# Four-head graph attention on one core: the last weighting put ahead of the third head's output, and two PSUM pairs exchanged between turned h1 and the fourth head

## The chip, the cores and the metric

One core of a Trainium2 chip runs the whole program. The metric is the time of the program on the device in microseconds; lower is better. TensorE (PE), VectorE (DVE), ScalarE (ACT), GpSimd (POOL) and the DMA queue of SyncE (SP) each run their own list of instructions in order, and semaphores are all that ties the lists together.

## The reference, cut to what matters

Sixteen graphs (B) of 1024 nodes (N) with 256 features (D), two attention layers one after the other:

```
# layer 0: the softmax over adjacency-masked scores, then a weighted sum
h = relu(layernorm(x))
e = leaky_relu(einsum('bid,bjd->bij', h * a_0, h), 0.2)   # where adj == 1
x = x + einsum('bij,bjd->bid', softmax(e), h)
# layer 1: four heads of 64
h1 = relu(layernorm(x))
hw = einsum('bnd,hde->bhne', h1, W)
w = leaky_relu(e_src[i] + e_dst[j], 0.01)   # by the type of the edge, -1e9 where adj == 0
out = relu(softmax(w) @ hw + bias) + hw
x = x + layernorm_of_each_head(out) * gamma + beta
```

The kernel has a fast path for inputs of this kind (`plain_path`, the subject here) and a general one, which isn't run for them.

## The kernel before, in words

The graphs go through a software pipeline. A pass g works on three graphs: layer 0 of graph g, layer 1 of graph g-1, and the end of layer 1 of graph g-2. There are 18 passes; 0, 16 and 17 are partly empty. Passes 0, 1 and 14 to 17 are written out, passes 2 to 13 are a loop whose body holds two passes, so that a taken branch of each engine stands behind passes 3, 5, 7, 9 and 11. The order inside a pass is written by hand for each engine (`one_pass` in each engine's block).

A pass on PE begins with the second half of the turning (transposing) of h1 (`turn_h1(g-1, 1)`, L766). Then come eight blocks of scores (`scores`, L721 and L727), with the projection of h1 by W (L776) and small turns between them. After that come the 32 units of layer 1 (`unit`, L813). A unit is one head and one block of 128 source nodes: PE multiplies the weighted mask `qs` with `hb` and adds into `n_ps`, four matmuls in the trace. Between units stand the eight sums of layer 0 (`sum0`, L755), the turning of each head's result (`turn_head`, L827), the turning of the next graph's h (`turn_h`, L704, at unit 24), and, ahead of unit 31, the first half of the turning of h1 (`turn_h1(g, 0)`, at TURN1_AT = 31).

DVE makes the operand of each unit (`weigh`, L1153, called by `units(first, last)`). Four buffers `qs` form a ring, so weigh u waits until unit u-4 is done. Among the weighings DVE does, near the end of a pass, four times two instructions of `scale_hT` (L1058, L1059), which read the turned h of the next graph out of `e_ps[0]` and `e_ps[1]`. The output of a head is `head(g, h)` (L1159 to L1173): it takes numerator and denominator out of PSUM, divides (signal `head_done`), adds, and takes statistics. Heads 0 to 2 have it inside the pass, the fourth head (h = 3) has it at the beginning of the next pass. ACT copies PSUM to SBUF: `copy_h1T` (L943) the two halves of turned h1, `copy_head` (L970) a head's sums to `nT`, `copy_hw` (L950) the projection; `norm1` (L886 into f_ub) makes h1.

PSUM is four pairs of banks: `e_ps[0]`, `e_ps[1]`, `om_ps`, `n_ps`. Which of them a step writes is fixed by the tuples `head_in` and `h1T_in`. The times of PSUM's reuse are kept by waits written by hand (`need(engine, semaphore, count)`).

Of the kernel before, what the change touches and what calls it, by code (L numbers as in the profile page):

```python
# [19 lines left out]
C = D // P  # L20
K0 = 4
H, E, T1 = 4, 64, 5
# [529 lines left out]
def need(eng, signal, value):  # L552

    if not isinstance(value, int) or value > 0:
        eng.wait_ge(signal, value)


def plain_path(nc, k, ins, out, flag):
# [11 lines left out]
    with ExitStack() as ctx:  # L570
# [53 lines left out]
        e_ps = [pb(f"e{i}_ps", [P, 2, 512]) for i in range(2)]  # L624
        om_ps = pb("om_ps", [P, 2, 512])
# [2 lines left out]
        o_ps = (om_ps[:, 0, :], om_ps[:, 1, :])  # L628
        u_turned = om_ps[0:3 * H, 1, :].bitcast(BF16)
        spread_in = (n_ps, om_ps, om_ps, om_ps)  # L630
        h1T_in = om_ps
        ends_turned, tops_all = n_ps[0:2 * H, 0, 0:P], n_ps[:, 1, 0:2 * H]
        low_turned, low_all = e_ps[0][0:1, 0, 0:P], e_ps[0][:, 1, 0:1]
        head_in = (e_ps[1], e_ps[0], om_ps, e_ps[1])
        num = lambda h: head_in[h][:, :, 0:4 * (E + 1)].rearrange("p a (r e) -> p a r e", r=4)

        S = {n: ctx.enter_context(nc.semaphore("f_" + n)) for n in (

            "x_in adj_in first0_in first1_in first2_in first3_in out_stored "

            "e_ready o_ready hT_psum h1T_psum pj_ready ut_psum ub_psum unit_done head_psum ends_psum tops_psum low_psum lows_psum "

            "pos_ready h_hi_ready pT_ready p_ready h0_ready h1_ready hT_ready h1T_ready hw_ready ex_ready ut_ready ub_ready nT_ready mt_ready "

            "t_ready one_ready pT_lo_ready h_lo_ready low_ready low1_ready bias_ready x1_ready x1_step ln1_step st0_ready st1_ready "
# [49 lines left out]
        def _(pe):  # L695
# [8 lines left out]
                    last = pe.transpose(e_ps[c][:, r // 4, (r % 4) * P:(r % 4 + 1) * P], hf[:, r, c * P:(c + 1) * P], ident[:])  # L704
                last.then_inc(S["hT_psum"], 1)

            def scores(g, r, do2):
                n = g * R + r
                e = e_ps[r % 2]
                if r == 0:  # L710
                    need(pe, S["hT_ready"], (g + 1) * 2 * C)
                    need(pe, S["ahT_ready"], (g + 1) * 2 * C)
                if r == 1 and do2:
                    need(pe, S["head_done"], (g - 1) * H)
                if r >= 2:
                    need(pe, S["t_ready"], n - 1)
                for half_ in range(2):
                    cols = slice(half_ * 512, (half_ + 1) * 512)
                    for c in range(C):
                        for i, (a, b) in enumerate(PRODUCTS):  # L720
                            pe.matmul(e[:, half_, :], ahT[a][:, c, r * P:(r + 1) * P], hT[b][:, c, cols],  # L721
                                      start=(c == 0 and i == 0), stop=False)
                    if half_ == 0:
                        need(pe, S["off_ready"], n + 1)

                    for kk in range(4):
                        last = pe.matmul(e[:, half_, kk * P:(kk + 1) * P], off[:, half_ * 4 + kk, r * P:(r + 1) * P], identb[:],  # L727
                                         start=False, stop=(kk == 3))
                last.then_inc(S["e_ready"], 1)
# [26 lines left out]
                                         start=(a == 0 and b == 0 and j == 0), stop=(a == 1 and j == R - 1))  # L756
                last.then_inc(S["o_ready"], 1)

            def turn_h1(g, c):
                if c == 0:  # L760
                    need(pe, S["h1_ready"], g + 1)
                    need(pe, S["head_done"], (g - 1) * H + 3)
                else:
                    need(pe, S["h1T_ready"], g * C + 1)
                for r in range(R):
                    last = pe.transpose(h1T_in[:, r // 4, (r % 4) * P:(r % 4 + 1) * P], h1[:, r, c * P:(c + 1) * P], ident[:])  # L766
                last.then_inc(S["h1T_psum"], 1)

            def project(g):
                need(pe, S["h1T_ready"], g * C + C)  # L770
                need(pe, S["nT_ready"], g * H)
                for r in range(R):
                    if r >= 2:
                        need(pe, S["hw_ready"], g * R + r - 1)
                    for c in range(C):
                        last = pe.matmul(n_ps[:, r % 2, 0:WF], h1T[:, c, r * P:(r + 1) * P], wf[:, c, :],  # L776
                                         start=(c == 0), stop=(c == C - 1))
                    last.then_inc(S["pj_ready"], 1)
# [25 lines left out]
            def unit(g, u):  # L804
                h, j = u // R, u % R
                need(pe, S["q_ready"], g * UNITS + u + 1)
                if u == 0:
                    need(pe, S["hb_ready"], g + 1)
                    need(pe, S["ub_ready"], g * H + 1)
                if j == 0:  # L810
                    need(pe, S["nT_ready"], g * H + h)
                for half_ in range(2):
                    last = pe.matmul(n_ps[0:E + 1, half_, :], hb[:, j, h, :], qs[u % Q_RING][:, half_ * 512:(half_ + 1) * 512],  # L813
                                     start=(j == 0), stop=(j == R - 1))
                last.then_inc(S["unit_done"], 1)

            def turn_head(g, h, tiles):
                need(pe, S["nT_ready"], g * H + h + 1)
                if h == 0:
                    need(pe, S["t_ready"], tiles)  # L820
                    need(pe, S["head_done"], g * H)
                if h == 1:
                    need(pe, S["bias_ready"], tiles // R if isinstance(tiles, int) else g + 2)
                if h == 2:
                    need(pe, S["x1_ready"], tiles)
                for i in range(R):
                    last = pe.transpose(num(h)[:, i // 4, i % 4, :], nT[:, i * P:(i + 1) * P], ident[0:E + 1, 0:E + 1])  # L827
                last.then_inc(S["head_psum"], 1)

            def one_pass(g, p, do0, do1, do2, more):  # L830
                tiles = (g + 1) * R if do0 else B * R

                def units(first, last):
                    for u in range(first, last):
                        unit(g - 1, u)
                if do1:
                    turn_h1(g - 1, 1)
                for r in range(R):
                    if do0:
                        scores(g, r, do2)  # L840
                    if do2 and r == 0:
                        turn_head(g - 2, H - 1, tiles)
                    if do1:
                        if r == 0:
                            project(g - 1)
                        if r == 1:
                            turn_ends(g - 1)
                        if r == 2:
                            spread_tops(g - 1)
                        if r == 3:  # L850
                            turn_u(g - 1)
                        if r == 4:
                            spread_u(g - 1, 0)
                            spread_u(g - 1, 1)
                        if r == 5:
                            spread_u(g - 1, 2)
                            units(0, 2)
                        if r == 6:
                            spread_u(g - 1, 3)
                            units(2, EARLY)  # L860
                for u in range(EARLY, UNITS):
                    if do0 and u == 6:
                        turn_low(g)
                    if do0 and u == 7:
                        spread_low(g)
                    if do0 and u in SUM_AT:
                        sum0(g, SUM_AT.index(u), do1)
                    if do1 and u in HEAD_AT:
                        turn_head(g - 1, HEAD_AT.index(u), tiles)
                    if more and u == TURN_AT:  # L870
                        turn_h(g + 1, 0)
                        turn_h(g + 1, 1)
                    if do0 and u == TURN1_AT:
                        turn_h1(g, 0)
                    if do1:
                        unit(g - 1, u)
            turn_h(0, 0)
            turn_h(0, 1)
            passes(pe, one_pass)

        @block.scalar
# [140 lines left out]
        def _(dve):  # L1022
# [205 lines left out]
            def one_pass(g, p, do0, do1, do2, more):  # L1228
                def units(first, last):
                    for u in range(first, last if do1 else first):  # L1230
                        weigh(g - 1, 1 - p, u)
# [85 lines left out]
                units(29, 30)  # L1317
                if more:
                    scale_hT(g + 1, 1, 1)
                units(30, 31)  # L1320
                if do1:
                    head(g - 1, 2)
                units(31, 32)
            stats_of_x(0, 0)
            shifted(0, mv0, rstd0, shift0, S["rstd0_ready"], S["sh0_ready"])
            for c in range(C):
# [86 lines left out]
```

## Time and profile before

| | us |
|---|---|
| median of 3 runs | 2143.51 (2143.34 to 2146.43) |
| the profiled execution, its own time | 2140.86 |
| its span, first to last instruction | 2138.9 |
| PE busy | 1992.8 (93%) |
| DVE busy | 1757.4 (82%) |
| ACT busy | 989.6 (46%) |
| POOL busy | 392.0 (18%) |

PE is busy for most of the span, and DVE is not far from it. The granted clock of TensorE was 0.985 in the mean. A pass in the middle takes some 126 to 129 us. What matters for a change of order is therefore where within a pass one of the two engines stands and waits for the other.

### The profile page before, as it was taken

The page shows a single profiled execution, that of the slowest core. Times are in us where ns is not written, and L with a number is a line of the kernel's source. Part 1 is how long each engine was busy: PE and PEld are TensorE (multiplying, and loading weights), DVE is VectorE, ACT ScalarE, POOL GpSimd, SP SyncE. Part 2 cuts the span into 40 slices and gives each one's busy share as a digit, 9 for nine tenths or more (in the row PEclk, how much of TensorE's full clock was granted, in tenths as well). Part 3 has the DMA queues.
Part 4 walks back from the last instruction along what each step waited for, and adds up shares of the span by engine and source line. Part 5 has one row for each costly group of instructions (what it writes and reads, how often), then busy time and mean ns, then how long its engine had stood idle before and what let it go on. Part 6 is the DMA issues. An engine that isn't in the chain of part 4 may idle for free.

```text
span 2138.9 us, 27609 instructions
## 1 busy us (share of the span) xinstructions
PE 1992.8 (93%) x9613; PEld 1198.7 (56%) x9613; DVE 1757.4 (82%) x3346; ACT 989.6 (46%) x1265; POOL 392.0 (18%) x290
## 2 busy tenths in 40 slices
PE   4889999999999999999999999999999999999984
PEld 3765555665556556555565555566555555655521
DVE  2558889797988979798897978979798897979785
ACT  1654454544545445454545445454454544545310
POOL 2111202222021221202222120222201122120101
PEclk9999999999999999999999999999999999999987
DMA  4211112021111202121030211202111120200000
GB/s 113 71 48 50 30 58 62 21 89 31 60 40 40 79 21 79 30 69 42 20 99 21 69 31 50 69 20 89 31 60 40 38 81 21 79 10 21 1 20 20
DMA packets 168788, 102.89 MB, mean 48 GB/s; under 512 B 4799, under 2 KB 168642, under 8 KB 168642
## 3 DMA queue, kind: packets, MB, share of 16 engines
q1 hardware_dynamic: 168576, 100.94, 15.5%
q8 instruction: 90, 1.47, 0.3%
q14 instruction: 56, 0.46, 0.1%
q10 hardware_dynamic: 66, 0.01, 0.0%
HBM read 84.17 MB, written 16.78 MB: 47 GB/s over the span
## 4 chain that ended last, share of the span: by engine, by line
DVE 50%; PE 27%; issue 14%; ACT 2%; DMA 2%; POOL 2%; DVEq 1%; SPq 0%; POOLq 0%; ACTq 0%
DVE f_qs L1153 22%; PE f_e_ps L721 11%; PE f_n_ps L813 7%; PE f_n_ps L776 4%; DVE f_ahT_pT_lo L1090 3%; DVE f_xs L1097 2%; DVE f_ahT_pT_hi L1090 2%; DVE f_hst L1173 2%; DMA f_adj<-in_adj 2%; DVE f_y L1170 2%; DVE f_y L1166 2%; DVE f_stats L1050 2%; PE f_e_ps L727 2%; DVE f_hT_hs_lo L1058 2%; DVE f_ahT_pT_lo L1059 1%
## 5 line engine op out<-in xcount | busy, mean ns | idle before, releaser
L813 PE MATMUL f_n_ps<-f_qs,f_hb 128*65 128x512 f32 x2048 | 933.0, 596 | 30.2 <-DVE f_qs L1153 25.2
L1153 DVE SCALAR_TENSOR_TENSOR f_qs<-f_ub,f_V,f_mT 128x1024 f32<-128x1024 f32 x512 | 669.6, 1324 | 9.7 <-PE f_n_ps L813 7.5
L813 PEld LDWEIGHTS f_n_ps<-f_qs,f_hb 128*65 128x65 f32 x2048 | 267.0, 138 | 499.3 <-issue 433.0
L919 ACT ACTIVATE f_T<-f_e_ps 128x1024 f32<-128x1024 f32 x128 | 131.0, 1024 | 280.0 <-PE f_e_ps L727 280.0
L1065 DVE CUSTOM_DVE_ANT_0 f_T<-f_e_ps,f_T 128x1024 f32<-128x1024 f32 x128 | 156.2, 1221 | 113.6 <-issue 61.8
L721 PE MATMUL f_e_ps<-f_hT_hs_hi,f_ahT_pT_hi 128*128 128x512 f32 x512 | 236.3, 462 | 5.0 <-DVE f_ahT_pT_lo L1059 5.0
L1355 POOL TENSOR_TENSOR f_hrstd<-f_hvar,half 128x32 f32<-128x32 f32 x16 | 118.4, 7402 | 467.1 <-DVE f_hvar L1188 467.1
L721 PE MATMUL f_e_ps<-f_hT_hs_lo,f_ahT_pT_hi 128*128 128x512 f32 x512 | 201.8, 394 | 0.0
L721 PE MATMUL f_e_ps<-f_hT_hs_hi,f_ahT_pT_lo 128*128 128x512 f32 x512 | 201.6, 394 | 0.0
L1364 POOL TENSOR_SCALAR f_off<-f_adj 128x1024 bf16<-128x1024 uint32 x120 | 151.5, 1263 | 191.5 <-DMA f_adj<-in_adj 155.3
L1351 POOL TENSOR_TENSOR f_idle_p<-one 128x1 f32<-128x1 f32 x96 | 41.3, 430 | 780.7 <-DMA f_adj<-in_adj 780.7
L970 ACT ACTIVATE f_nT<-f_n_ps 65x1024 f32<-65x1024 f32 x64 | 65.1, 1017 | 256.7 <-PE f_n_ps L813 256.7
L755 PE MATMUL f_om_ps<-f_hT_hs_hi,f_ahT_pT_hi 128*128 128x258 f32 x1024 | 166.2, 305 | 7.9 <-ACT f_ahT_pT_hi L936 6.7
L755 PE MATMUL f_om_ps<-f_hT_hs_hi,f_ahT_pT_lo 128*128 128x258 f32 x1024 | 169.7, 308 | 2.2 <-DVE f_ahT_pT_lo L1090 2.1
L936 ACT ACTIVATE f_ahT_pT_lo<-f_T,f_small 128x1024 fp32r<-128x1024 f32 x64 | 73.3, 1146 | 201.5 <-PE f_om_ps L755 201.5
L755 PEld LDWEIGHTS f_om_ps<-f_hT_hs_hi,f_ahT_pT_hi 128*128 128x128 f32 x1024 | 135.7, 191 | 48.1 <-issue 43.6
L755 PEld LDWEIGHTS f_om_ps<-f_hT_hs_hi,f_ahT_pT_lo 128*128 128x128 f32 x1024 | 136.4, 190 | 35.6 <-issue 31.8
L937 ACT ACTIVATE f_T<-f_T,f_small 128x1024 f32<-128x1024 f32 x128 | 145.3, 1135 | 0.0
L925 ACT ACTIVATE f_mT<-f_T,one 128x1024 uint8<-128x1024 f32 x128 | 144.8, 1143 | 0.3 <-DVE f_nm L1065 0.3
L936 ACT ACTIVATE f_ahT_pT_hi<-f_T,f_small 128x1024 fp32r<-128x1024 f32 x64 | 73.3, 1146 | 129.9 <-PE f_om_ps L755 92.4
L776 PE MATMUL f_n_ps<-wf,f_ub 128*128 128x264 f32 x512 | 121.5, 391 | 9.2 <-ACT f_hw L950 8.9
L1355 POOL TENSOR_TENSOR f_rstd<-f_var,half 128x8 f32<-128x8 f32 x32 | 69.0, 2157 | 279.2 <-DVE f_var L1039 279.1
(142 smaller groups left out, 2632.1 us busy)
## 6 DMA issues: line engine op xcount, KB each, us to landing
f_adj<-in_adj SPq DMA_DIRECT2D x120, 512.0 KB, 3.8
f_xs<-in_x SPq DMA_DIRECT2D x16, 1024.0 KB, 5.7
out<-f_y SPq DMA_DIRECT2D x16, 1024.0 KB, 4.5
f_qs<-in_adj SPq DMA_DIRECT2D x8, 512.0 KB, 6.1
wa<-in_L_gnn_W SPq DMA_DIRECT2D x4, 64.0 KB, 2.2
aT<-in_L_gnn_a SPq DMA_DIRECT2D x4, 1.0 KB, 2.2
attn_rows<-in_L_gnn_a_src ACTq DMA_DIRECT2D x1, 5.0 KB
attn_rows<-in_L_gnn_a_dst ACTq DMA_DIRECT2D x1, 5.0 KB
```

What stands on the lines that cost most here:

```text
L721: pe.matmul(e[:, half_, :], ahT[a][:, c, r * P:(r + 1) * P], hT[b][:, c, cols], start=(c == 0 and i == 0), stop=False)
L755: last = pe.matmul(o_ps[i % 2][:, 0:width], pT[i % 2][a][:, j, :], hs[b][:, j, 0:width], start=(a == 0 and b == 0 and j == 0), stop=(a == ...
L776: last = pe.matmul(n_ps[:, r % 2, 0:WF], h1T[:, c, r * P:(r + 1) * P], wf[:, c, :], start=(c == 0), stop=(c == C - 1))
L813: last = pe.matmul(n_ps[0:E + 1, half_, :], hb[:, j, h, :], qs[u % Q_RING][:, half_ * 512:(half_ + 1) * 512], start=(j == 0), stop=(j == R ...
L919: act.activation(T[:, r, :], flat(e_ps[r % 2][:]), ACT.Relu, scale=4.0).then_inc(S["pos_ready"], 1)
L925: act.activation(mT[p][:, j, :], T[:, j, :], ACT.Identity, bias=one[:], scale=-EDGE).then_inc(S["mt_ready"], 1)
L936: act.activation(pT[i % 2][0], t, ACT.Exp, bias=bias, scale=-1.0).then_inc(S["pT_ready"], 1)
L937: act.activation(t, t, ACT.Exp, bias=bias, scale=-1.0).then_inc(S["p_ready"], 1)
L1065: dve.tensor_tensor_reduce(T[:, r, :], flat(e_ps[r % 2][:]), T[:, r, :], -SLOPE0, 3.0e38, ALU.add, ALU.min, nm[:, r:r + 1]).then_inc(S["t_ ...
L1153: dve.scalar_tensor_tensor(qs[u % Q_RING][:], ub[h], V[:, j, h:h + 1], mT[p][:, j, :], ALU.max, ALU.mult)\
L1355: pool.tensor_tensor(out_[:], ve[:], half[:, 0:n], ALU.pow).then_inc(ready, 1)
L1364: pool.tensor_scalar(off[:, :, j * P:(j + 1) * P], source, BIG, -BIG, ALU.mult, ALU.add).then_inc(S["off_ready"], 1)
```

## The change

Three things are exchanged. First, on DVE the last weighting of a pass (u = 31) goes ahead of the output of the third head (`head(g - 1, 2)`), where it stood behind it. Second, h1 is turned into `e_ps[1]` instead of `om_ps`. Third, the fourth head is turned into `om_ps`, where the third head was turned too, instead of `e_ps[1]`. The waits on PE follow the new owners: the first half of turned h1 waits for the scaled h of the next graph (`ahT_ready`, the last reader of `e_ps[1]`) instead of for the third head's output; the second block of scores waits for the copies of turned h1 instead of for the fourth head's output; and the turning of the fourth head waits for the third head's output.

```
-        h1T_in = om_ps
+        h1T_in = e_ps[1]
...
-        head_in = (e_ps[1], e_ps[0], om_ps, e_ps[1])
+        head_in = (e_ps[1], e_ps[0], om_ps, om_ps)
...
-            def scores(g, r, do2):
+            def scores(g, r, do1):
...
-                if r == 1 and do2:
-                    need(pe, S["head_done"], (g - 1) * H)
+                if r == 1 and do1:
+                    need(pe, S["h1T_ready"], g * C)
...
-            def turn_h1(g, c):
+            def turn_h1(g, c, turned=0):
                 if c == 0:
                     need(pe, S["h1_ready"], g + 1)
-                    need(pe, S["head_done"], (g - 1) * H + 3)
+                    need(pe, S["ahT_ready"], turned * 2 * C)
...
+                if h == 3:
+                    need(pe, S["head_done"], g * H + 3)
...
-                        turn_h1(g, 0)
+                        turn_h1(g, 0, g + 2 if more else 0)
...
-                units(30, 31)
+                units(30, 32)
                 if do1:
                     head(g - 1, 2)
-                units(31, 32)
```

What stands in a row on DVE at the end of a pass in the loop, before (f_qs is the weighted mask, f_nsum to f_hst are a head's output, f_ahT_pT_lo is the last scaling of the next graph's h):

```order
L1059 SCALAR_TENSOR_TENSOR f_ahT_pT_lo<-f_e_ps,aT,f_ahT_pT_hi 128x512
L1153 SCALAR_TENSOR_TENSOR f_qs<-f_ub,f_V,f_mT 128x1024
L1159 TENSOR_SCALAR f_nsum<-f_om_ps 128x8
L1162 RECIPROCAL f_ninv<-f_nsum 128x8
L1166 TENSOR_TENSOR f_y<-f_om_ps,f_ninv 128x8x64
L1170 SCALAR_TENSOR_TENSOR f_y<-f_y,f_hw 128x8x64
L1173 BN_STATS f_hst<-f_y 128x6 x8
L1153 SCALAR_TENSOR_TENSOR f_qs<-f_ub,f_V,f_mT 128x1024
```

And with the change (line numbers are two higher there):

```order
L1061 SCALAR_TENSOR_TENSOR f_ahT_pT_lo<-f_e_ps,aT,f_ahT_pT_hi 128x512
L1155 SCALAR_TENSOR_TENSOR f_qs<-f_ub,f_V,f_mT 128x1024 x2
L1161 TENSOR_SCALAR f_nsum<-f_om_ps 128x8
L1164 RECIPROCAL f_ninv<-f_nsum 128x8
L1168 TENSOR_TENSOR f_y<-f_om_ps,f_ninv 128x8x64
L1172 SCALAR_TENSOR_TENSOR f_y<-f_y,f_hw 128x8x64
L1175 BN_STATS f_hst<-f_y 128x6 x8
```

The second weighting moved up past the twelve instructions of the head's output; nothing was added or taken away.

On PE, the end of one pass and the beginning of the next with the semaphores that are waited for, before (f_ub holds h1 there):

```order
L766 MATMUL f_om_ps<-ident,f_ub 128x128 [waits f_head_done,f_h1_ready]
L766 MATMUL f_om_ps<-ident,f_ub 128x128 x7
L555 REGISTER_ALU
L813 MATMUL f_n_ps<-f_qs,f_hb 65x512 [waits f_q_ready]
L813 MATMUL f_n_ps<-f_qs,f_hb 65x512
L555 ISA
L766 MATMUL f_om_ps<-ident,f_ub 128x128 [waits f_h1T_ready]
```

With the change:

```order
L555 ISA [waits f_h1_ready]
L766 MATMUL f_e_ps<-ident,f_ub 128x128 [waits f_ahT_ready]
L766 MATMUL f_e_ps<-ident,f_ub 128x128 x7
L555 REGISTER_ALU
L813 MATMUL f_n_ps<-f_qs,f_hb 65x512 [waits f_q_ready]
L813 MATMUL f_n_ps<-f_qs,f_hb 65x512
L555 REGISTER_ALU
L766 MATMUL f_e_ps<-ident,f_ub 128x128 [waits f_h1T_ready]
```

The order of the matmuls is as it was; the target of the turn and what it waits for have changed.

Still on PE, behind the first block of scores, where the fourth head is turned, before:

```order
L727 MATMUL f_e_ps<-identb,f_off 128x128 x4
L555 REGISTER_ALU
L827 MATMUL f_e_ps<-ident,f_nT 128x65 [waits f_nT_ready]
L827 MATMUL f_e_ps<-ident,f_nT 128x65 x7
L555 REGISTER_ALU
L776 MATMUL f_n_ps<-wf,f_ub 128x264 [waits f_nT_ready,f_h1T_ready]
```

With the change:

```order
L727 MATMUL f_e_ps<-identb,f_off 128x128 x4
L555 REGISTER_ALU
L829 MATMUL f_om_ps<-ident,f_nT 128x65 [waits f_head_done,f_nT_ready]
L829 MATMUL f_om_ps<-ident,f_nT 128x65 x7
L555 REGISTER_ALU
L776 MATMUL f_n_ps<-wf,f_ub 128x264 [waits f_nT_ready,f_h1T_ready]
```

The turn of the fourth head has a second wait, on `head_done`, and another target.

## Rows read from the trace of the kernel before

**Rows 1.** The page's part 1: busy us, share of span, instructions

```profile
PE 1992.8 (93%) x9613; PEld 1198.7 (56%) x9613; DVE 1757.4 (82%) x3346; ACT 989.6 (46%) x1265; POOL 392.0 (18%) x290
```

**Rows 2.** Waits of PE: us in total, times, longest us

```profile
PE f_n_ps L813 <- DVE f_qs L1153: 25.2, 28, 1.3
```

**Rows 3.** Timeline of DVE at a pass's end: start us, us, engine, line, [idle before]

```profile
1130.48 0.73 DVE L1059 SCALAR_TENSOR_TENSOR f_ahT_pT_lo<-f_e_ps,aT,f_ahT_pT_hi 128x512 fp32r<-128x512 f32 x1
1131.14 1.27 DVE L1153 SCALAR_TENSOR_TENSOR f_qs<-f_ub,f_V,f_mT 128x1024 f32<-128x1024 f32 x1
1132.34 0.15 DVE L1159 TENSOR_SCALAR f_nsum<-f_om_ps 128x8 f32<-128x8 f32 x1
...
1132.76 0.69 DVE L1166 TENSOR_TENSOR f_y<-f_om_ps,f_ninv 128x512 f32<-128x512 f32 x1
...
1135.23 1.26 DVE L1153 SCALAR_TENSOR_TENSOR f_qs<-f_ub,f_V,f_mT 128x1024 f32<-128x1024 f32 x1
1143.19 0.17 DVE L1159 TENSOR_SCALAR f_nsum<-f_e_ps 128x8 f32<-128x8 f32 x1 [6.69 <-PE f_e_ps L827]
```

**Rows 4.** Timeline of PE over the same end of a pass

```profile
1132.46 1.93 PE L813 MATMUL f_n_ps<-f_qs,f_hb 128*65 128x512 f32 x4 [0.52 <-DVE f_qs L1153]
1134.23 1.04 PE L766 MATMUL f_om_ps<-ident,f_ub 128*128 128x128 f32 x8
1136.56 1.93 PE L813 MATMUL f_n_ps<-f_qs,f_hb 128*65 128x512 f32 x4 [1.29 <-DVE f_qs L1153]
1138.32 1.04 PE L766 MATMUL f_om_ps<-ident,f_ub 128*128 128x128 f32 x8
1139.12 0.48 PE L721 MATMUL f_e_ps<-f_hT_hs_hi,f_ahT_pT_hi 128*128 128x512 f32 x1
```

**Rows 5.** Timeline of ACT over the same end of a pass

```profile
1135.30 1.02 ACT L943 ACTIVATE f_ub<-f_om_ps 128x1024 f32<-128x1024 f32 x1 [6.79 <-PE f_om_ps L766]
```

**Rows 6.** Timeline of PE at the end of pass 15

```profile
2020.20 1.04 PE L766 MATMUL f_om_ps<-ident,f_ub 128*128 128x128 f32 x8
2021.07 1.88 PE L813 MATMUL f_n_ps<-f_qs,f_hb 128*65 128x512 f32 x4
2022.79 1.04 PE L766 MATMUL f_om_ps<-ident,f_ub 128*128 128x128 f32 x8
```

**Rows 7.** Timeline of PE at a pass's end with the loop's taken branch

```profile
1007.66 1.93 PE L813 MATMUL f_n_ps<-f_qs,f_hb 128*65 128x512 f32 x4 [1.29 <-DVE f_qs L1153]
...
1011.53 1.09 PE L766 MATMUL f_om_ps<-ident,f_ub 128*128 128x128 f32 x8 [1.94 <-issue]
1012.38 0.48 PE L721 MATMUL f_e_ps<-f_hT_hs_hi,f_ahT_pT_hi 128*128 128x512 f32 x1
```

**Rows 8.** Timeline of DVE: weigh 30 of the passes before and after

```profile
1002.24 1.27 DVE L1153 SCALAR_TENSOR_TENSOR f_qs<-f_ub,f_V,f_mT 128x1024 f32<-128x1024 f32 x1
...
1257.45 1.27 DVE L1153 SCALAR_TENSOR_TENSOR f_qs<-f_ub,f_V,f_mT 128x1024 f32<-128x1024 f32 x1
```

**Rows 9.** Timeline of DVE at the last block of scores

```profile
1186.95 1.22 DVE L1065 CUSTOM_DVE_ANT_0 f_T<-f_e_ps,f_T 128x1024 f32<-128x1024 f32 x1 [2.05 <-issue]
```

**Rows 10.** Windows: stretch, us, busy PE, PEld, DVE, ACT, POOL, granted clock, DMA

```profile
1189.20:1257.40 68.20, 67.92 (x331) 39.96 (x330) 67.21 (x124) 32.87 (x44) 14.24 (x12) 1.00 0.25 78
```

**Rows 11.** Timeline of DVE and of ACT at the end of pass 0

```profile
120.23 0.74 DVE L1059 SCALAR_TENSOR_TENSOR f_ahT_pT_lo<-f_e_ps,aT,f_ahT_pT_hi 128x512 fp32r<-128x512 f32 x1
...
117.24 4.04 ACT L886 ACTIVATE f_ub<-f_xs,f_shift,f_rstd 128x256 f32<-128x256 f32 x8 [1.41 <-DVE f_shift L1044]
```

**Rows 12.** Groups by line: xcount, busy us, mean ns, idle before

```profile
L1144 DVE CAST f_parts<-f_argu 128x32 bf16<-128x32 f32 x16 | 8.0, 499 | 0.5
```

**Rows 13.** Timelines of DVE and of POOL within the scores of that pass

```profile
1160.89 0.18 DVE L1140 CAST f_parts<-f_argu 128x32 bf16<-128x32 f32 x1
...
1161.35 1.07 DVE L1144 CAST f_parts<-f_argu 128x32 bf16<-128x32 f32 x1
...
1161.34 1.04 POOL L1364 TENSOR_SCALAR f_off<-f_adj 128x1024 bf16<-128x1024 uint32 x1
```

More of the change, by code:

```diff
@@ L839, in one_pass @@
                     if do0:
-                        scores(g, r, do2)
+                        scores(g, r, do1)
                     if do2 and r == 0:
```

## The prediction, on record before the changed kernel ran

> **What bounds the kernel now.** I read the page's busy shares first: PE 93%, DVE 82% [rows 1]. With two engines that full, the question is where in a pass PE stands still, so the waits of PE come next. One row there belongs to the change: the matmuls of a unit waited for the weighted mask f_qs 28 times, 25.2 us in all, 1.3 us at the longest [rows 2]. The timelines of DVE and PE at the end of a pass show what these 28 are: two in each of 14 passes, the longer one ahead of unit 31 with 1.29 us, the shorter one ahead of unit 30 with 0.52 us [rows 4]; 14 x (1.29 + 0.52) = 25.3, so all 28 are accounted for. These are passes 1 to 14. In pass 15 the same place has no wait [rows 6].
>
> Why unit 31 waits: DVE ends weigh 30 at 1132.41 (1131.14 + 1.27), takes the output of the third head from 1132.34 on, and begins weigh 31 only at 1135.23, to end at 1136.49; PE begins the unit at 1136.56 [rows 3, 4]. PE had ended the turn of h1 at 1135.27 (1134.23 + 1.04) [rows 4]. Afterwards it is DVE that has nothing to do: 6.69 us until the turn of the fourth head arrives [rows 3]. So at this place the work that PE needs stands behind work that nobody needs soon.
>
> The rest of a pass tells whether a microsecond won here lasts. In the scores PE leads: the last leaky step of DVE stood 2.05 us idle before it began at 1186.95 [rows 9]. From there to the next weigh 30 DVE leads or nearly: of the 68.20 us from 1189.20 on it is busy 67.21, and PE 67.92, at a granted clock of 1.00 [rows 10]. Both chains start from PE's scores, hence from the moment at which PE begins the pass.
>
> **The change part by part.**
>
> *Weigh 31 ahead of the third head.* Nothing is added. Two weighings in a row begin 1.20 us apart (1132.34 - 1131.14, the next instruction's start in [rows 3]), so weigh 31 begins at 1132.34 and ends by 1133.61. It does need unit 27 to be done, four buffers back, and PE is in unit 30 by 1132.46 [rows 4]. PE itself then sets the time of unit 31: unit 30 until 1134.39, the turn of h1, and then the unit. How soon a unit follows a turn without a wait is seen in pass 15: 2021.07 - 2020.20 = 0.87 us after the turn's start, and the second turn 2022.79 - 2021.07 = 1.72 us after the unit's [rows 6]. With these, unit 31 begins at 1134.23 + 0.87 = 1135.10 instead of 1136.56, and the second turn at 1136.82 instead of 1138.32: 1.50 us sooner. That holds for the 14 - 5 = 9 ends of passes without the loop's branch.
>
> *The five ends with the branch.* There the second turn begins 1011.53 - 1007.66 = 3.87 us after unit 31, against 1138.32 - 1136.56 = 1.76 elsewhere [rows 4, 7]. I keep these 3.87 us as they are, so that only the unit's own 1.46 us are won. Sum: 9 x 1.50 + 5 x 1.46 = 20.8 us.
>
> *What the third head's output does later.* It takes 1135.23 - 1132.34 = 2.89 us [rows 3] and moves to 1133.54 to 1136.43, into DVE's idle time, of which 6.69 - 1.50 = 5.2 us are left after PE's advance. If that cover were gone it would cost up to 2.89 us a pass. Its quotient, for which `head_done` stands, would be out of PSUM at 1132.76 + 0.69 + 1.20 = 1134.65.
>
> *h1 into the other pair.* The first turn now waits for the last scaling of h, done at 1130.48 + 0.73 = 1131.21, 3.0 us ahead of the turn at 1134.23 [rows 3, 4]. Cost nothing. In pass 0, which has no units, the scaling ends at 120.23 + 0.74 = 120.97 and h1 at 117.24 + 4.04 = 121.28 [rows 11]: 0.3 us to spare, nothing again, and at worst once.
>
> *The fourth head into the third's pair.* PE's turn waits in addition for the quotient of the third head, ready at 1134.65. The fourth head's first DVE step, which follows the turn, stood at 1143.19 [rows 3] and would stand at 1141.69; the margin is over 6 us. Behind the wait stand the projection and all scores, so a miss would cost in full; I see none. For the semaphore itself I have no row of its own. The turn of h1 carries two waits and began at 1134.23, before the modelled end of unit 30 at 1134.39 [rows 4]: no cost can be seen. Its bounds are 0 and the 0.05 us between weigh 31's end (1136.49) and the matmul that it releases (1136.56), rounded down; times 15 turns in a row of scores, 0 to 0.8 us. I take 0.3. The new wait of the second block of scores replaces an old one, and the copy that it waits for ends before the scores are through.
>
> *What is late next.* Ahead of the second turn, ACT's copy of the first half: 1135.30 + 1.02 = 1136.32 [rows 5], and the turn would begin at 1136.82. Pass 15 has just this spacing and shows no wait [rows 6]. Ahead of unit 30, the 0.52 us remain, since weigh 30 isn't moved.
>
> *The ends of the program.* In passes 15 and 16 PE already runs without this wait [rows 6], so nothing comes from them.
>
> **Does the time won last?** A natural experiment stands in the trace. After the end with the branch, PE began its scores 1012.38 - 1002.24 = 10.14 us after weigh 30; after the next end, without it, 1139.12 - 1131.14 = 7.98 us [rows 3, 4, 7, 8]. From the scores to the next weigh 30 it then took 1131.14 - 1012.38 = 118.76 and 1257.45 - 1139.12 = 118.33 us. So a pass that begins 2.16 us sooner relative to DVE is not longer behind it. An advance of 1.50 us should be kept too.
>
> **One term that luck decides.** The cast at L1144 in the scores took 1.07 us in this pass, where a cast of the same shape took 0.18; it began at 1161.35, while GpSimd's mask (L1364) ran 1161.34 to 1162.38 [rows 13]. The mean of the 16 casts, 499 ns [rows 12], says how many were hit: (16 x 0.499 - 16 x 0.18) / 0.87 = 6. PE waits for this cast with its next turn, so each hit costs nearly 0.87 us. The shared port rule of the Trainium skill (SBUF — State Buffer, section "SBUF: two separate sides") says the same: whichever of the two starts first holds the port pair for its whole instruction, and the other is blocked. By that rule a tenth of a microsecond in the two starts decides each time, and the sum could come out anywhere between 2117.8 and 2129.1 us; by the count of the rows it is 2123.0. Both starts hang on the pass's beginning, so I expect about 6 again, with 0 or 13 as the ends: 6 x 0.87 = 5.2 us less or 7 x 0.87 = 6.1 us more.
>
> **The sum.** 20.8 - 0.3 = 20.5 us. Against the profiled execution's own 2140.86 us that makes 2120.4. The median of the runs shown is 2143.51, 2.65 us above it, so the median should be 2123.0 us, 1.0% faster.
>
> **The rivals.**
> 1. *As forecast*, chance 0.79. Own range from the casts' 5.2 and 6.1: 2117.8 to 2129.1.
> 2. *Half is given back inside the pass*, 0.09: the DVE chain behind the last leaky step gets longer, because some release in it (a DMA for POOL's masks, the ring) doesn't come sooner. 2143.5 - 10.2 = 2133. For it: PE and DVE are both over 98% busy there [rows 10], so there is no slack to hide anything. Against it: the natural experiment above.
> 3. *The time comes back in full or the wait just moves*, 0.04: 2143.5. This needs the 1.29 us to turn up in front of unit 30 or the second turn, and the rows give each of those its own time.
> 4. *More than forecast*, 0.06: PE's sequencer no longer stands at the wait of unit 31 and reaches the branch sooner, hidden behind the unit. At most 3.87 - 1.76 = 2.11 us at each of 5 ends, 10.6 us: 2112.4.
> 5. *Slower*, 0.02: the second turn waits for the copy of the first half, since h1's turns now have one pair and ACT's copy sits between them and unit 31. It is 0.50 us ahead in my working. It would have to be late by 1.50 + 0.50 = 2.0 us to eat the gain; at 3.0 us late in 14 passes the time is 2143.5 + 14 x 1.0 = 2157.5. ACT stood idle 6.79 us before that copy [rows 5], so it has nothing to be late with.
>
> **How the numbers follow.** Faster by over 0.2% (4.3 us, about what a measurement of this kernel can tell from none) are cases 1, 2 and 4: 0.94. The same: case 3, 0.04. Slower: case 5, 0.02. The likeliest case gives 2123.0. For 8 in 10 I take its range with a little of case 4 below, 2117.0 to 2129.5.
>
> **What would show it.** Right: the PE row of waits for f_qs falls from 28 to 14 times and from 25.2 to about 7 us, all of them ahead of unit 30; unit 31 begins 0.87 us after the turn; the second turn follows 1.72 us later without idle time; the first step of the fourth head on DVE has about 5.2 us idle before it instead of 6.69; pass length falls by about 1.5 us. Wrong: a wait for f_ub (L943) ahead of the second turn; a wait for f_y ahead of the fourth head's turn; an unchanged pass length with DVE idle somewhere in its long stretch; or a count of slow casts far from 6.

## The result

| | before | with the change |
|---|---|---|
| median of 4 runs, us | 2144.97 (2143.34 to 2148.89) | 2114.43 (2112.80 to 2115.66) |
| ratio | | 0.9855, 95% interval 0.9837 to 0.9872 |
| the profiled execution: its own time, span | 2140.86, 2138.9 | 2113.62, 2111.5 |

The kernel became 1.45% faster, where 1.0% was forecast; 2114.4 us lies below the range (2117.0 to 2129.5). Between the two profiled executions the span fell by 27.4 us, against 20.5 forecast. (Between the medians it is 30.5 us. The difference arises because the profiled execution of the kernel before, with 2140.86 us, was 4.1 us quicker than its median, and that of the changed kernel only 0.8 us.)

### The profile after

The page's part 1 of the changed kernel (the row of before is in [rows 1]): the busy times are the same within 3 us, so nothing got shorter; standing time went away.

```profile
PE 1991.5 (94%) x9613; PEld 1200.0 (57%) x9613; DVE 1756.2 (83%) x3346; ACT 989.7 (47%) x1265; POOL 389.5 (18%) x290
```

The waits of PE in the changed kernel: us in total, times, longest.

```profile
PE f_n_ps L813 <- DVE f_qs L1155: 7.0, 14, 0.5
...
PE f_e_ps L766 <- issue: 1.7, 5, 0.5
```

The waits for f_qs fell from 28 times and 25.2 us [rows 2] to 14 times and 7.0 us, and those left are the ones ahead of unit 30. The second row counts the five turns behind the loop's branch; in the kernel before the same row read

```profile
PE f_om_ps L766 <- issue: 9.0, 5, 1.9
```

so 7.3 us of standing time that no semaphore accounts for went as well. The prediction had left this row aside.

The end of a pass without the branch, DVE and then PE, from the timelines of the changed kernel (those of before are in [rows 3, 4]):

```profile
1117.26 2.46 DVE L1155 SCALAR_TENSOR_TENSOR f_qs<-f_ub,f_V,f_mT 128x1024 f32<-128x1024 f32 x2
1119.65 0.15 DVE L1161 TENSOR_SCALAR f_nsum<-f_om_ps 128x8 f32<-128x8 f32 x1
...
1127.81 0.17 DVE L1161 TENSOR_SCALAR f_nsum<-f_om_ps 128x8 f32<-128x8 f32 x1 [5.18 <-PE f_om_ps L829]
```

```profile
1118.59 1.93 PE L813 MATMUL f_n_ps<-f_qs,f_hb 128*65 128x512 f32 x4 [0.52 <-DVE f_qs L1155]
1120.35 1.04 PE L766 MATMUL f_e_ps<-ident,f_ub 128*128 128x128 f32 x8
1121.23 1.88 PE L813 MATMUL f_n_ps<-f_qs,f_hb 128*65 128x512 f32 x4
1122.94 1.04 PE L766 MATMUL f_e_ps<-ident,f_ub 128*128 128x128 f32 x8
1123.73 0.48 PE L721 MATMUL f_e_ps<-f_hT_hs_hi,f_ahT_pT_hi 128*128 128x512 f32 x1
```

Unit 31 follows the turn after 0.88 us and the second turn follows after 1.71 us, both without idle time; DVE stands 5.18 us ahead of the fourth head. From the start of weigh 30 to the first scores it is 1123.73 - 1117.26 = 6.47 us, where it was 7.98 [rows 3, 4]: 1.51 us.

At an end with the branch the timeline of PE reads in the changed kernel (before: [rows 7]):

```profile
996.33 1.88 PE L813 MATMUL f_n_ps<-f_qs,f_hb 128*65 128x512 f32 x4
998.61 1.09 PE L766 MATMUL f_e_ps<-ident,f_ub 128*128 128x128 f32 x8 [0.39 <-issue]
999.45 0.48 PE L721 MATMUL f_e_ps<-f_hT_hs_hi,f_ahT_pT_hi 128*128 128x512 f32 x1
```

The turn begins 998.61 - 996.33 = 2.28 us after unit 31 instead of 3.87. Weigh 30 had begun at 992.37, so the scores began 7.08 us after it, instead of 10.14: 3.06 us won at this end, twice what an end without the branch gives.

The branch itself is in the records of PE's sequencer (PEldq), which show with a query for the line of the loop. First the kernel before, then the changed one, each over the end of pass 7; the columns are the count, ns, and the first and last start:

```profile
L658 PEldq ALU_OP  x1: 32/32/32, 1007.7 to 1007.7; - x1
L658 PEldq COMPARE_BRANCH  x1: 3598/3598/3598, 1007.8 to 1007.8; - x1
```

```profile
L658 PEldq ALU_OP  x1: 32/32/32, 994.9 to 994.9; - x1
L658 PEldq COMPARE_BRANCH  x1: 3447/3447/3447, 995.0 to 995.0; - x1
```

It takes 3.4 to 3.6 us here, 3.30 to 3.60 us over all five ends of both kernels. Before, it began at 1007.8, just as unit 31 began (1007.66). With the change it began at 995.0, ahead even of the first matmul of the turn (995.46). What is the same in both is its distance to weigh 31: this ended at 1006.34 + 1.27 = 1007.61 before, and at 992.37 + 2.46 = 994.83 after, and the branch began 0.15 us later each time. In the packed trace, in ns resolution, all five ends of both kernels have this 0.15 us. The DMA records of the same trace show what else happens then: 0.92 to 1.00 us after each of these ten branches began, one packet of 16384 bytes of an instruction queue started, and none did at the branch that wasn't taken.

The chain of work that ended last, over the same two places, says it in another way, before and after (start us, us, what):

```profile
1006.42 1.20 DVE f_qs L1153
1007.62 0.04 issue
1007.66 1.93 PE f_n_ps L813 x4
1009.59 1.94 issue
1011.53 1.09 PE f_om_ps L766 x8
```

```profile
992.44 1.20 DVE f_qs L1155
993.65 0.04 issue
993.69 1.93 PE f_n_ps L813 x4
995.62 0.87 PE f_e_ps L766 x8
996.50 1.72 PE f_n_ps L813 x4
998.21 0.39 issue
998.61 1.09 PE f_e_ps L766 x8
```

Before, the chain goes through weigh 31 and then through 1.94 us in which PE stands while its sequencer is at the branch. After, it goes through weigh 30, and PE stands only 0.39 us behind its queued work.

The slow casts (before: [rows 12]) stayed at six of 16:

```profile
L1146 DVE CAST f_parts<-f_argu 128x32 bf16<-128x32 f32 x16 | 7.9, 496 | 0.5
```

### The profile page after: what moved, and what is told of

Same layout as the page of the kernel before. It is cut to its first block, busy times and chain, and to the rows that moved or that the text cites. A ratio compares the mean times of both kernels' runs of the same rounds, so it can differ in the third digit from the quotient of the medians.

```text
span 2111.5 us, 27625 instructions
## 1 busy us (share of the span) xinstructions
PE 1991.5 (94%) x9613; PEld 1200.0 (57%) x9613; DVE 1756.2 (83%) x3346; ACT 989.7 (47%) x1265; POOL 389.5 (18%) x290
## 4 chain that ended last, share of the span: by engine, by line
DVE 48%; PE 30%; issue 14%; ACT 2%; DMA 2%; POOL 2%; DVEq 1%; SPq 0%; POOLq 0%; ACTq 0%
DVE f_qs L1155 21%; PE f_e_ps L721 11%; PE f_n_ps L813 8%; PE f_n_ps L776 4%; DVE f_ahT_pT_lo L1092 3%; DVE f_xs L1099 2%; DVE f_ahT_pT_hi L1092 2%; PE f_e_ps L727 2%; DVE f_stats L1052 2%; DVE f_hT_hs_lo L1060 2%; DMA f_adj<-in_adj 2%; DVE f_xb L1219 1%; PE f_e_ps L766 1%; DVE f_y L1172 1%; DVE f_y L1168 1%
## 5 line engine op out<-in xcount | busy, mean ns | idle before, releaser
L1155 DVE SCALAR_TENSOR_TENSOR f_qs<-f_ub,f_V,f_mT 128x1024 f32<-128x1024 f32 x512 | 668.5, 1324 | 10.6 <-PE f_n_ps L813 8.3
```

Source lines behind the costliest of these rows:

```text
L1155: dve.scalar_tensor_tensor(qs[u % Q_RING][:], ub[h], V[:, j, h:h + 1], mT[p][:, j, :], ALU.max, ALU.mult)\
```

## The experiments

Theory A: at the 14 pass ends PE stood at unit 31's wait for weigh 31, and PE's sequencer stood there too. The instructions of the turn and of the unit can lie in PE's queue while the sequencer is already at the branch; the branch begins shortly after the last semaphore it has to wait for, here 0.15 us after the end of weigh 31. So the change gives 1.45 to 1.50 us at each end and, at the five ends with the taken branch, some 1.5 us more. Rival B: the surplus comes from inside the passes (GpSimd holding up fewer casts, or a shorter chain on DVE).

All times of the kernel before in the first four runs: median 2143.48 us; in the last four: 2144.76 us. "Scores after weigh 30" is the time from the start of weigh 30 to the first matmul of the scores, read from the trace at each end, first the nine without the branch, then the mean of the five with it. Of the nine, single ones were longer: pass 1 in experiments 6, 7 and 8 (6.63, 6.21 and 6.64 us), pass 13 in experiment 7 (5.82), and in experiment 8 pass 7 (5.93). "Held by GpSimd" counts the instructions of the row of small casts and subtractions that took over 0.8 us, and in brackets the last casts among them, which are all that the prediction counted.

| kernel | median us | ratio (95%) | scores after weigh 30, us | branch after weigh 31's end, us | held by GpSimd |
|---|---|---|---|---|---|
| before | 2144.97 | | 7.98; 9.99 | 0.15 | 7 (6) |
| the change | 2114.43 | 0.9855 (0.9837 to 0.9872) | 6.47; 7.02 | 0.15 | 6 (6) |
| 1 order alone | 2127.94 | 0.9929 (0.9908 to 0.9950) | 7.07; 8.45 | 1.41 to 1.51 | 8 (8) |
| 2 PSUM alone | 2142.81 | 0.9990 (0.9978 to 1.0002) | 7.98; 10.08 | 0.15 | 8 (7) |
| 3 odd passes | 2125.70 | 0.9919 (0.9897 to 0.9941) | 6.48 or 7.98; 7.08 | 0.15 | 6 (6) |
| 4 even passes | 2133.29 | 0.9950 (0.9934 to 0.9967) | 6.48 or 7.98; 10.24 | 0.15 | 3 (3) |
| 5 before, written out | 2131.26 | 0.9936 (0.9919 to 0.9952) | 7.98; no branch | | 12 (1) |
| 6 change, written out | 2109.37 | 0.9834 (0.9818 to 0.9851) | 6.48; no branch | | 11 (0) |
| 7 turn at unit 30 | 2110.52 | 0.9837 (0.9821 to 0.9854) | 5.74; 7.10 | 0.15 | 10 (10) |
| 8 turn at 30, written out | 2100.95 | 0.9798 (0.9781 to 0.9814) | 5.74; no branch | | 11 (0) |

### 1. The order alone

```
 # kernel before
-                units(30, 31)
+                units(30, 32)
                 if do1:
                     head(g - 1, 2)
-                units(31, 32)
```

> Only the order on DVE is changed (weigh 31 ahead of the third head's output); turned h1 stays in om_ps and the fourth head in e_ps[1], with the old waits. Theory A (PE's unit 31 is released by its turn of h1, and the loop's branch by PE's last semaphore wait ahead of it): the turn now waits for the third head's quotient, 3.5 us after the start of weigh 30 instead of starting at 3.1 us, so 0.9 us are won at each of 9 pass ends and about 1.7 us at each of the 5 with the branch, 16 us in all, ratio 0.992. Rival (the exchange of PSUM pairs matters nothing, the order is all): the whole gain of the change, 27 us, ratio 0.987.

Measured 2127.94 us, ratio 0.9929. Theory A's 0.992 is met, the whole gain isn't there. The waits of PE show what the exchange of PSUM pairs is for:

```profile
PE f_n_ps L813 <- DVE f_qs L1153: 7.0, 15, 0.5
PE f_om_ps L766 <- issue: 5.9, 5, 1.5
PE f_om_ps L766 <- DVE f_y L1166: 5.5, 14, 0.4
```

The turn of h1 waits 14 times for the third head's quotient (f_y), since both own om_ps; and the sequencer waits there too, so that the branch begins only 1.41 to 1.51 us after weigh 31's end, and PE stands 5.9 us at the five branches together. The trace fits theory A here as well: the branch begins 0.37 to 0.47 us after the quotient's end, and the eight matmuls of the turn and the four of unit 31 are in the list between that wait and the branch.

### 2. The PSUM pairs and waits alone

```
 # changed kernel
-                units(30, 32)
+                units(30, 31)
                 if do1:
                     head(g - 1, 2)
+                units(31, 32)
```

> Only the PSUM pairs and PE's waits are changed, DVE keeps the old order. Theory A: no pair was waited for in the kernel before, unit 31 and the branch still wait for weigh 31, so nothing changes, ratio 1.000, branch still begins 0.15 us after weigh 31's end and PE's next turn 3.6 to 3.9 us after unit 31. Rival: part of the gain of the change comes from PE no longer standing at the third head's quotient ahead of the turn; then 5 to 8 us less, ratio 0.997.

2142.81 us, ratio 0.9990 with an interval that holds 1 and leaves out the rival's 0.997: no change that can be seen, as theory A has it. The branch starts 0.15 us after weigh 31's end at all five ends, and the turn follows unit 31 after 3.52 to 4.05 us (3.6 to 3.9 expected).

### 3 and 4. The change in odd or even passes alone

```
 # changed kernel, odd passes; for the even ones p == 0
-                units(30, 32)
+                units(30, 32 if p == 1 else 31)
                 if do1:
                     head(g - 1, 2)
+                units(32 if p == 1 else 31, 32)
```

> The changed kernel, but weigh 31 goes ahead of the third head's output in odd passes alone (7 with the wait, 5 of them followed by the loop's taken branch). Theory A (branch begins 0.15 us after the end of weigh 31 and takes 3.3 to 3.6 us): 7 x 1.45 + 5 x 1.5 = 17.7 us won, ratio 0.992. Rival B (the surplus over 20 us comes from inside the passes, such as fewer casts held up by GpSimd): half of 27, 13.7 us, ratio 0.9936.

> The same in even passes alone (7 with the wait, none followed by the branch). Theory A: 7 x 1.49 = 10.4 us won, ratio 0.995, and PE's turn still 3.6 to 3.9 us after unit 31 at the five branches. Rival B: 13.7 us, as in the odd passes, ratio 0.9936.

Odd passes 0.9919, even passes 0.9950: theory A's 0.992 and 0.995, and not 0.9936 twice. But the intervals (0.9897 to 0.9941 and 0.9934 to 0.9967) overlap a little, and each of them just holds the rival's 0.9936, so the times don't decide, and the weight lies on the traces. PE's waits in the one with odd passes, then in the one with even passes:

```profile
PE f_n_ps L813 <- DVE f_qs L1155: 17.0, 23, 1.3
...
PE f_e_ps L766 <- issue: 1.9, 5, 0.7
```

```profile
PE f_n_ps L813 <- DVE f_qs L1155: 16.1, 22, 1.3
PE f_e_ps L766 <- issue: 10.2, 5, 2.1
```

Both have halved the wait for f_qs. The 9 us of the branch go away only where the passes ahead of the branch have the new order. In the one with even passes the turn still follows unit 31 after 3.87 to 4.07 us at the five branches (3.6 to 3.9 expected).

### 5 and 6. All passes written out

```
 # kernel before, and changed kernel
-            if last > 2:
-                with eng.Fori(2, last, 2) as g:
-                    one_pass(g, 0, True, True, True, True)
-                    one_pass(g + 1, 1, True, True, True, True)
-            for g in range(max(last, 2), B + 2):
+            for g in range(2, B + 2):
```

> The kernel before with all 18 passes written out, so that no engine takes a branch between passes. Theory A: at five pass ends PE's next turn follows unit 31 after 1.77 us instead of 3.6 to 3.9, 5 x 1.95 = 9.8 us won, 2133.7 us, ratio 0.995. Rival (the branch costs nothing by itself, the fetch of instructions is late either way): ratio 1.000, and gaps of PE without a releaser at other places.

> The changed kernel with all passes written out. Theory A: only the rest of the branch, 5 x 0.5 = 2.5 us, is left to win, about 2112 us, ratio 0.985; so without branches the change is worth 14 x 1.50 = 21 us, the sum that was predicted, and not 28. Rival B (the surplus comes from inside the passes): the difference to the kernel before with all passes written out stays 27 to 30 us, here 2104 to 2107 us, ratio 0.982.

2131.26 and 2109.37 us. The difference is 21.9 us (between the spans, 2129.7 and 2107.9, it is 21.8), where rival B had 27 to 30; with the loop it was 30.5 us between the medians and 27.4 between the spans. Without branches the change is worth the 21 us that 14 ends of 1.50 us make. Rival B is out; its other ground, the stretches between the ends, is gone through in the next section. Experiment 5's own rival is out too: its ratio 0.9936 leaves out 1.000, and PE's waits have no row without a releaser at the turn any more.

Taken singly, both kernels came out below their forecasts (by 2.4 and 2.6 us in the medians). Between the profiled executions writing out the passes saved 9.2 us for the kernel before (9.8 expected) and 3.6 us for the changed one (2.5 expected), so for the former the traces show no surplus. It isn't a matter of fewer collisions with GpSimd either: they moved to other instructions of the same row, and there were more of them, 12 and 11 against 7 and 6. Two rows of experiment 6, in the view of groups, where the last cast is now undisturbed and the one before it is not:

```profile
L1138 DVE CAST f_parts<-f_argu 128x32 bf16<-128x32 f32 x16 | 10.1, 630 | 0.5
...
L1142 DVE CAST f_parts<-f_argu 128x32 bf16<-128x32 f32 x16 | 2.9, 181 | 0.5
```

Where the surplus in the medians comes from stays open.

### 7 and 8. The first turn of h1 ahead of unit 30

```
 # changed kernel; experiment 8 has the passes written out too
-TURN1_AT = 31
+TURN1_AT = 30
```

> The changed kernel with the first half of h1 turned ahead of unit 30 instead of unit 31. The turn then fills the 0.52 us that PE waits for weigh 30. Theory A: unit 30 1.51, unit 31 3.23 and the next turn 4.95 us after the start of weigh 30 instead of 5.68, 0.73 us won at 9 pass ends; at the five branches nothing, since the branch is released by weigh 31, which does not move: 6.6 us, about 2108 us, ratio 0.983. Rival (the branch follows PE's matmuls, as the prediction took it): 14 x 0.73 = 10 us, ratio 0.981.

> Both: the earlier turn and all passes written out. Theory A: 14 x 0.73 + 2.5 = 12.7 us below the changed kernel, about 2102 us, ratio 0.980. Rival: no better than the earlier turn alone, 2105 to 2108 us.

Experiment 7, PE's timeline at an end without the branch and at one with it:

```profile
1118.48 1.04 PE L766 MATMUL f_e_ps<-ident,f_ub 128*128 128x128 f32 x8
1119.36 3.60 PE L813 MATMUL f_n_ps<-f_qs,f_hb 128*65 128x512 f32 x8
1122.79 1.04 PE L766 MATMUL f_e_ps<-ident,f_ub 128*128 128x128 f32 x8
1123.58 0.48 PE L721 MATMUL f_e_ps<-f_hT_hs_hi,f_ahT_pT_hi 128*128 128x512 f32 x1
```

```profile
993.19 3.60 PE L813 MATMUL f_n_ps<-f_qs,f_hb 128*65 128x512 f32 x8
998.18 1.09 PE L766 MATMUL f_e_ps<-ident,f_ub 128*128 128x128 f32 x8 [1.40 <-issue]
```

No wait for a weighing is left at either. But at the end with the branch PE has only got there earlier to stand longer, 1.40 us instead of 0.39: the scores begin 7.10 us after weigh 30 in the mean, where it was 7.02 in the changed kernel. Theory A said that these five ends would give nothing. The median is 2110.52 us, 3.9 us below the changed kernel's 2114.43, where 6.6 were expected; between the profiled executions it is 0.9 us only. In these two traces the 14 ends gave 5.7 us, but the stretches from the scores to the next weigh 30 took 3.9 us more in sum. Ten casts were held instead of six, which may be a part of it; the rest, and the timed runs, stay open.

With the passes written out (experiment 8) the time is 2100.95 us, expected about 2102, ratio 0.9798. It is the fastest kernel here, 13.5 us below the changed one. Against experiment 6, which has no branches either, the earlier turn gave 8.4 us, where 14 x 0.73 = 10.2 were to be had.

## Why the prediction was wrong in size, point by point

- *Weigh 31 ahead of the third head: 1.46 to 1.50 us an end.* Right: 1.50 us in the mean of the nine ends without the branch, with the very distances (0.87 and 1.72 us) that were taken from pass 15. Together they gave 13.5 us.
- *The five ends with the branch, "I keep these 3.87 us as they are".* This is the step that failed. The distance from unit 31 to the second turn was no property of the branch; it was the branch's 3.30 to 3.60 us counted from weigh 31's end. It began 0.10 us after unit 31, and PE stood for what ran past the 1.77 us that the next turn comes behind the unit anyway. When the end of weigh 31 moved up by 2.91 us (from 5.37 to 2.46 us after the start of weigh 30), the branch moved with it, while unit 31 moved by 1.45 us only. From weigh 30 to the scores these ends took 9.99 us before and 7.02 after, in the mean: 5 x 2.97 = 14.8 us, where 7.3 were forecast. That is 7.5 us too little, more than the whole error in the span (27.4 against 20.5). Its mechanism stood among the rivals (the fourth) with a chance of 0.06 and a ceiling of 10.6 us. The trace of before had what would have settled it: the branch's own record on PE's sequencer begins 0.15 us after weigh 31's end at all five ends.
- *The third head's output under DVE's idle time.* Right: 5.18 us of idle time remain, 5.2 were forecast.
- *h1 into e_ps[1], the fourth head into om_ps, and their waits: 0 to 0.8 us, 0.3 taken.* Right as far as can be seen: the trace has no wait for `head_done` or for the scaled h at any end, and the nine ends without the branch take 7.98 us in experiment 2 as before. A cost of 0.3 us in the whole is too small for the times of experiment 2. But the exchange matters: without it the new order gives 15.5 us instead of 30.5 (experiment 1), because the third head's quotient then ends up ahead of the turn.
- *What is late next.* Right: weigh 30's 0.52 us at 14 ends, 7.0 us in all, and no wait for ACT's copy. The copy ended at 1122.45, 0.49 us ahead of the second turn (0.50 forecast). Experiment 7 took the wait for weigh 30 away but for one of 0.5 us.
- *Does the time won last?* Right. The 15 stretches from the first scores of a pass to its weigh 30 took 1765.8 us before and 1764.9 us with the change. Single ones differ by up to 1.0 us either way, but in sum they gave nothing back, and they hold none of the surplus that rival B looked for in them.
- *The casts that GpSimd holds up.* About 6 was right (496 ns in the mean, 499 before). The written-out kernels show that the term is wider than one cast: 12 and 11 instructions of that row were held there, most of them not the last cast. The price of nearly 0.87 us a hit, which the prediction took without a test, looks too high. In the ten traces, the stretches of passes 2 to 13 that don't follow a taken branch took 118.25 us with an instruction held (47 of them) and 117.67 without (38), a difference of 0.6 us. That these two groups differ in nothing else isn't shown.
- *The sum.* The 14 ends took 121.7 us before and 93.4 after, 28.4 us less with the decimals kept. The start of the program was 1.5 us later in this execution (the first scores behind pass 0 began at 127.57 us instead of 126.04), the 15 stretches gave 0.8 us, and the end behind them took 0.4 us more. That makes 27.3 us, all that lies between the spans. With the branch's 7.5 us the forecast for the median would have been 2115.5 us, within the runs (2112.80 to 2115.66).

## What to carry to other kernels

A gap ahead of an instruction behind a taken branch is not a constant to be carried along: look up when the engine's sequencer reached the branch, and what it had waited for last. Moving that last wait forward hides the branch behind work that is already queued, and shortening the engine's work without moving the wait does nothing at those places. Where an operation takes a buffer over from work that is being moved back, the buffers have to change owners together with the order; here half of the gain depended on it.

## What the runs showed of the hardware

- The loop's taken branch held PE's sequencer for 3.25 to 3.80 us in the seven kernels that have it (83 ns where it wasn't taken). At the pass ends a program without it saves what sticks out behind the queued work: 2.0 us each in the kernel before, 0.5 us in the changed one. The Trainium skill says that a taken branch whose target lies outside the fetched window waits for a DMA that brings it (Runtime: NRT & Kernel Launch, section "Instruction fetch mechanics"). These records agree: the packet of the instruction queue starts 0.92 to 1.00 us into each taken branch of the kernel before and of the changed one, and the records add the length. The taken branches of the other four engines at the same loop took 0.04 to 0.07 us.
- PE's sequencer runs well ahead of its matmuls: at 995.0 us it was at the branch, with the last matmul of unit 30, the eight of the turn and the four of unit 31 all still to begin.
- A cast of 0.18 us on DVE took 0.94 to 1.07 us when it began while a mask of GpSimd was under way (kernel before, six times), and with the passes written out the same loss turned up at the instructions a few hundred ns earlier.
